# Gate stage of a layer kernel folded into its closing stage

### Which function is being tuned?

```python
xn = _layernorm(x)                      # x: 2 x 2048 x 256
s = attn(xn)                            # 16 heads, keys and values with relative positions, then Wo, bo
def attn(x):
    ...
    out = jnp.einsum('bhlr,bhrd->bhld', attn, V)
    out = out + jnp.einsum('bhlr,lrd->bhld', attn, rel_v)
    return out.transpose(0, 2, 1, 3).reshape(B, L, D) @ Wo.T + bo
def ffn(x):
    y1 = _ln(x + _mha(x, ...), ln1_g, ln1_b)
    y2 = _ln(y1 + _moe(y1, wg, w1, b1, w2, b2), ln2_g, ln2_b)   # 8 experts, top 1, capacity 512
    return y2
g = _silu(ffn(xn))                      # silu(z) = z * sigmoid(z)
x = x + s * g
```

### What does the change do?

- The gate stage is removed, with its DRAM tensor `gate_rows`. The routing stage stores the rows y1 to DRAM (`attended_rows`) instead; the factors and row numbers stay on chip to the end.
- The closing stage gathers the experts' rows itself (GpSimd, four gathers a chunk, those of the first four chunks ahead of its first addition) and loads y1. It normalises with a scale and a shift on ScalarE, and makes z * (1 + tanh(z/2)), with the factor 0.5 in the last operation.
- Its loads go through four buffers (`NBUF`) in place of two, and SyncE stores the results.
- `value_sums` is stored with 17 columns a head (`VW`) in place of 32.

```diff
+NBUF = 4
...
     tmp = sb("tmp", [P, NT])
     pp, pt = ps("pp", n), ps("pt", n)
     s_cst, s_v, s_exp, s_hot, s_cum, s_sc = sem("c_cst"), sem("c_steps"), sem("c_exp"), sem("c_hot"), sem("c_cum"), sem("c_scattered")
-    s_slot = sem("c_slots")
+    s_slot, s_kept = sem("c_slots"), sem("c_kept")
 
     with nc.Block() as block:
         @block.sync
         def _(sp):
             sp.dma_start(cst[:], ins["consts"]).then_inc(s_cst, 16)
+            sp.dma_start(dr["y1"].rearrange("(t p) n -> p t n", p=P), y1_all[:]).then_inc(s_kept, 16)
+            sp.wait_ge(s_kept, 16)
 
         @block.scalar
         def _(act):
...
-def phase_gate(nc, ins, dr, sem, sb, ps):
...
-    pvt = sb("pvt", [P, 2 * P])
+    pvt = sb("pvt", [P, HH, VW])
...
-                nc.scalar.activation(pvt[:], tps[:, 0:2].rearrange("p q l -> p (q l)"), ACT.Copy).then_inc(S["pvt"], 1)
+                nc.scalar.activation(pvt[:], tps[:, 0:2].rearrange("p q (c v) -> p (q c) v", v=VP)[:, :, 0:VW], ACT.Copy).then_inc(S["pvt"], 1)
...
-                pool.dma_start(dr["pv"][ds(gg, 1)].rearrange("g p n -> p (g n)"), pvt[:]).then_inc(otout, 16)
+                pool.dma_start(dr["pv"][ds(gg, 1)].rearrange("g p n -> p (g n)"), pvt[:].rearrange("p h v -> p (h v)")).then_inc(otout, 16)
...
-    pv, rel = sb("pv6", [P, 2, CH, 2, HH, VP]), sb("rel6", [P, 2, CH, 2, HH, DK])
+    pv, rel = sb("pv6", [P, NBUF, CH, 2, HH, VW]), sb("rel6", [P, NBUF, CH, 2, HH, DK])
+    x, y1, z = sb("x6", [P, NBUF, CH, D]), sb("y16", [P, NBUF, CH, D]), sb("z6", [P, NBUF, CH, D])
     num = sb("num6", [P, 2, CH, 2, HH, DK])
     rden = sb("rden6", [P, 2, CH, 2, HH])
     oT = sb("oT6", [P, 2, 2, CH * P])
-    x, g, y = sb("x6", [P, 2, CH, D]), sb("g6", [P, 2, CH, D]), sb("y6", [P, 2, CH, D])
+    stat, mv = sb("stat6", [P, CH, 6]), sb("mv6", [P, CH, 2])
+    std, rstd, shift = sb("std6", [P, CH]), sb("rstd6", [P, CH]), sb("shift6", [P, CH])
+    gz, y = sb("gz6", [P, 2, CH, D]), sb("y6", [P, 2, CH, D])
     pp = ps("p6", [P, CH, 512])
     tp = ps("t6", [P, 2, CH * P])
-    S = {n: sem("g_" + n) for n in "weights load0 load1 added normed turned evac proj post store0 store1".split()}
-    xv, gv, ov = (t.rearrange("(c a p) n -> p c a n", a=CH, p=P) for t in (ins["x"], dr["g"], ins["out"]))
+    S = {n: sem("g_" + n) for n in (
+        "weights load0 load1 load2 load3 gathered0 gathered1 gathered2 gathered3 added normed turned evac proj "
+        "z stats aggr eps std rstd n0 n1 n2 tanh gz post store0 store1").split()}
+    xv, yv, ov = (t.rearrange("(c a p) n -> p c a n", a=CH, p=P) for t in (ins["x"], dr["y1"], ins["out"]))
 
     with nc.Block() as block:
         @block.sync
         def _(sp):
+            sp.dma_start(ident[:], ins["consts"][:, C_ID:C_ID + P]).then_inc(S["weights"], 16)
             sp.dma_start(wo[:], ins["woAT"].rearrange("(k p) n -> p k n", p=P)).then_inc(S["weights"], 16)
-            sp.dma_start(bo[:], ins["boA"].partition_broadcast(P)).then_inc(S["weights"], 16)
-            sp.dma_start(ident[:], ins["consts"][:, C_ID:C_ID + P]).then_inc(S["weights"], 16)
-            for ch in range(NCH):
-                u = ch % 2
-                if ch >= 2:
-                    sp.wait_ge(S["post"], 3 * (ch - 1))
+            for t, n in ((bo, "boA"), (g2, "g2"), (b2, "b2ln")):
+                sp.dma_start(t[:], ins[n].partition_broadcast(P)).then_inc(S["weights"], 16)
+
+            def load(ch):
+                u = ch % NBUF
                 b, i0 = ch // 4, (ch % 4) * CH
+                sp.dma_start(y1[:, u], yv[:, ch]).then_inc(S[f"load{u}"], 16)
                 for half in range(2):
                     r = (2 * b + half) * NI + i0
+                    sp.dma_start(rel[:, u, :, half].rearrange("p a h d -> p a (h d)"), dr["rel"][r:r + CH].rearrange("g p n -> p g n")).then_inc(S[f"load{u}"], 16)
                     sp.dma_start(pv[:, u, :, half].rearrange("p a h d -> p a (h d)"), dr["pv"][r:r + CH].rearrange("g p n -> p g n")).then_inc(S[f"load{u}"], 16)
-                    sp.dma_start(rel[:, u, :, half].rearrange("p a h d -> p a (h d)"), dr["rel"][r:r + CH].rearrange("g p n -> p g n")).then_inc(S[f"load{u}"], 16)
                 sp.dma_start(x[:, u], xv[:, ch]).then_inc(S[f"load{u}"], 16)
-                sp.dma_start(g[:, u], gv[:, ch]).then_inc(S[f"load{u}"], 16)
+
+            for ch in range(NBUF):
+                load(ch)
+            for ch in range(NCH):
+                sp.wait_ge(S["post"], 3 * ch + 3)
+                sp.dma_start(ov[:, ch], y[:, ch % 2]).then_inc(S[f"store{ch % 2}"], 16)
+                if ch + NBUF < NCH:
+                    load(ch + NBUF)
+            for u in range(2):
+                sp.wait_ge(S[f"store{u}"], 16 * (NCH // 2))
 
         @block.gpsimd
         def _(pool):
+            def gather(ch):
+                for a in range(CH):
+                    t = ch * CH + a
+                    nc.gpsimd.indirect_dma_start(z[:, ch % NBUF, a, :], None, dr["yexp"],
+                                                 bass.IndirectOffsetOnAxis(ap=back_u[:, t:t + 1], axis=0)).then_inc(S[f"gathered{ch % NBUF}"], 16)
+
+            for ch in range(NBUF):
+                gather(ch)
             for ch in range(NCH):
-                u = ch % 2
-                pool.wait_ge(S[f"load{u}"], 96 * (ch // 2 + 1))
+                u = ch % NBUF
+                pool.wait_ge(S[f"load{u}"], 96 * (ch // NBUF + 1))
                 if ch >= 2:
                     pool.wait_ge(S["turned"], 2 * (ch - 1))
-                nc.gpsimd.tensor_tensor(num[:, u].rearrange("p a f h d -> p (a f h) d"),
+                nc.gpsimd.tensor_tensor(num[:, ch % 2].rearrange("p a f h d -> p (a f h) d"),
                                         pv[:, u].rearrange("p a f h d -> p (a f h) d")[:, :, 0:DK],
                                         rel[:, u].rearrange("p a f h d -> p (a f h) d"), ALU.add).then_inc(S["added"], 1)
+                if 0 < ch <= NCH - NBUF:
+                    pool.wait_ge(S["gz"], ch)
+                    gather(ch - 1 + NBUF)
 
         @block.tensor
         def _(pe):
-            pe.wait_ge(S["weights"], 48)
+            pe.wait_ge(S["weights"], 80)
 
             def turn(ch):
                 u = ch % 2
...
 
         @block.vector
         def _(dve):
-            dve.wait_ge(S["weights"], 48)
-
-            def normalise(ch):
-                u = ch % 2
+            dve.wait_ge(S["weights"], 80)
+
+            def statistics(ch):
+                u = ch % NBUF
+                dve.wait_ge(S[f"load{u}"], 96 * (ch // NBUF + 1))
+                dve.wait_ge(S[f"gathered{u}"], 64 * (ch // NBUF + 1))
+                for a in range(CH):
+                    t = ch * CH + a
+                    nc.vector.scalar_tensor_tensor(z[:, u, a, :], z[:, u, a, :], gate[:, t:t + 1], y1[:, u, a, :],
+                                                   ALU.mult, ALU.add).then_inc(S["z"], 1)
+                for a in range(CH):
+                    dve.wait_ge(S["z"], CH * ch + a + 1)
+                    nc.vector.bn_stats(stat[:, a, :], z[:, u, a, :]).then_inc(S["stats"], 1)
+                for a in range(CH):
+                    dve.wait_ge(S["stats"], CH * ch + a + 1)
+                    nc.vector.bn_aggr(mv[:, a, :], stat[:, a, :]).then_inc(S["aggr"], 1)
+                dve.wait_ge(S["aggr"], CH * ch + CH)
+                nc.vector.tensor_scalar(std[:], mv[:, :, 1], EPS, None, ALU.add).then_inc(S["eps"], 1)
+
+            def spread(ch):
+                dve.wait_ge(S["std"], ch + 1)
+                if ch:
+                    dve.wait_ge(S["n0"], CH * ch)
+                nc.vector.reciprocal(rstd[:], std[:]).then_inc(S["rstd"], 1)
+                dve.wait_ge(S["rstd"], 2 * ch + 1)
+                nc.vector.scalar_tensor_tensor(shift[:], mv[:, :, 0], -1.0, rstd[:], ALU.mult, ALU.mult).then_inc(S["rstd"], 1)
+
+            def attended(ch):
+                u = ch % NBUF
                 dve.wait_ge(S["added"], ch + 1)
-                nc.vector.reciprocal(rden[:, u].rearrange("p a f h -> p (a f h)").unsqueeze(2),
+                nc.vector.reciprocal(rden[:, ch % 2].rearrange("p a f h -> p (a f h)").unsqueeze(2),
                                      pv[:, u].rearrange("p a f h d -> p (a f h) d")[:, :, DK:DK + 1]).then_inc(S["normed"], 1)
                 dve.wait_ge(S["normed"], 2 * ch + 1)
-                flat = num[:, u].rearrange("p a f h d -> p (a f h) d")
-                nc.vector.tensor_tensor(flat, flat, rden[:, u].rearrange("p a f h -> p (a f h)").unsqueeze(2).to_broadcast([P, CH * 2 * HH, DK]),
+                flat = num[:, ch % 2].rearrange("p a f h d -> p (a f h) d")
+                nc.vector.tensor_tensor(flat, flat, rden[:, ch % 2].rearrange("p a f h -> p (a f h)").unsqueeze(2).to_broadcast([P, CH * 2 * HH, DK]),
                                         ALU.mult).then_inc(S["normed"], 1)
 
-            normalise(0)
-            for ch in range(NCH):
+            def affine(ch):
+                u = ch % NBUF
```

(89 more changed lines are left out.)

### Where does the old version spend its time?

One profiled execution on the slowest core, in us unless ns is written; L12 is line 12 of the kernel. 1 busy time (PEld: TensorE's weight loads), 2 busy tenths in 40 slices (PEclk: granted clock), 3 DMA queues, 4 the chain that ended last, 5 costly groups with the idle time before them and its releaser, 6 DMA issues. The chain is left out here.

```text
span 4160.8 us, 213517 instructions
## 1 busy us (share of the span) xinstructions
PE 3065.3 (74%) x89508; PEld 2537.3 (61%) x89508; DVE 3081.9 (74%) x3648; ACT 2272.8 (55%) x2665; POOL 815.9 (20%) x1300
## 2 busy tenths in 40 slices
PE   3775663602888888878888888888888789888623
PEld 1333442402677777767777766777777678777512
DVE  3665552195998888998888899888889998888612
ACT  1111220022777667777766677776667777666500
POOL 0112223120121122121122212211221221122210
PEclk9887776755899999999999999999999999999856
DMA  5665111214444444444444445444444444444243
GB/s 98 147 155 158 54 56 45 97 54 148 135 131 123 120 115 120 124 134 128 124 118 117 117 123 133 126 122 120 114 115 127 129 131 126 119 118 117 55 146 101
DMA packets 570024, 482.60 MB, mean 116 GB/s; under 512 B 204614, under 2 KB 437311, under 8 KB 568853
## 3 DMA queue, kind: packets, MB, share of 16 engines
q1 hardware_dynamic: 525974, 446.17, 39.5%
q0 software_dynamic: 38912, 19.01, 1.8%
q10 hardware_dynamic: 4224, 4.19, 0.3%
HBM read 394.07 MB, written 77.23 MB: 113 GB/s over the span
## 5 line engine op out<-in xcount | busy, mean ns | idle before, releaser
L1188 ACT ACTIVATE slots<-spp 128x1024 f32<-128x1024 f32 x1024 | 1049.0, 1026 | 813.2 <-PE spp L992 812.0
L1266 DVE TENSOR_TENSOR mxr<-mxr,slots 128x1024 f32<-128x1024 f32 x896 | 1092.4, 1219 | 252.2 <-ACT slots L1188 247.9
L1272 DVE TENSOR_TENSOR slots<-slots,mb 128x1024 f32<-128x1024 f32 x1024 | 1245.0, 1217 | 41.8 <-ACT mb L1199 37.9
L1192 ACT ACTIVATE slots<-slots 128x1024 f32<-128x1024 f32 x1024 | 1083.0, 1059 | 2.6 <-DVE slots L1272 2.1
L1247 POOL DMA_DIRECT2D relative_sums<-rsum x1024 | 576.7, 563 | 2456.2 <-DVE rsum L1293 2308.7
L992 PE MATMUL spp<-qst,kt 102*128 102x64 bf16 x16384 | 676.1, 195 | 244.5 <-DMA kt<-in_sel 196.4
L1001 PE MATMUL spp<-qbd,tks 128*128 128x64 f16 x23040 | 788.5, 192 | 66.7 <-issue 65.2
L1039 PE MATMUL pvps<-slots,vt 128*17 128x128 f32 x16384 | 649.1, 276 | 191.8 <-ACT slots L1192 82.5
L992 PEld LDWEIGHTS spp<-qst,kt 102*128 102x128 bf16 x16384 | 567.1, 99 | 350.5 <-issue 346.3
L1001 PEld LDWEIGHTS spp<-qbd,tks 128*128 128x128 f16 x23040 | 732.1, 97 | 77.4 <-issue 76.6
L1030 PE MATMUL ro<-tvs,slots 128*32 128x64 f32 x30720 | 578.1, 222 | 90.3 <-issue 76.8
(11 more groups left out here) (168 smaller groups left out, 2299.7 us busy)
## 6 DMA issues: line engine op xcount, KB each, us to landing
kt<-k_parts SPq DMA_DIRECT2D x1024, 192.0 KB
vt<-v_rows SPq DMA_DIRECT2D x1024, 68.0 KB, 2.5
qbd<-q_pair SPq DMA_DIRECT2D x128, 256.0 KB
kt<-in_sel SPq DMA_DIRECT2D x1024, 12.0 KB
relative_sums<-rsum POOLq DMA_DIRECT2D x1024, 4.0 KB, 2.4
v_rows<-vs SPq DMA_DIRECT2D x48, 272.0 KB, 3.6
q_parts<-part SPq DMA_DIRECT2D x96, 128.0 KB, 2.0
k_parts<-part SPq DMA_DIRECT2D x96, 128.0 KB, 2.0
```

The lines of the kernel that those rows point to most:

```text
L1188: nc.scalar.activation(slot(g2, SCORE[m]), spp[:, m % 2], ACT.Copy).then_inc(S["stored"], 1)
L1192: nc.scalar.activation(slot(g2, USE[m]), slot(g2, USE[m]), ACT.Exp).then_inc(S["prob"], 1)
L1266: nc.vector.tensor_tensor(mx[:], mx[:], slot(g2, SCORE[m]), ALU.max).then_inc(S["mxd"], 1)
L1272: nc.vector.tensor_tensor(tile, tile, mb[:, g2], ALU.subtract).then_inc(S["sub"], 1)
```

### What were the times without the change?

| | before |
|---|---|
| median of three runs | 4145.8 us (4144.83 to 4151.74) |
| profiled execution, its own time | 4162.49 us |
| its span in the trace | 4160.8 us |
| busy in the span: PE, DVE, ACT, POOL | 74%, 74%, 55%, 20% |
| granted TensorE clock over the span | 0.902 |
| stretch 815 to 960 us: PE, DVE busy | 0.00 us, 117.47 us |
| stretch 3975 to 4157 us: PE, DVE busy | 54.50 us, 41.47 us |
| same stretch: DMA share, GB/s | 0.35, 107 |

### What was expected?

It took the stages to run one after another, with VectorE the limit in the closing stage: 4145.8 - 158 (gate stage) - 35 (closing stage) + 3 (store of y1), about 3956 us, range 3934 to 3980 us.

### Did it help?

The kernel now needs 4.9% less time.

| | before | after |
|---|---|---|
| median | 4148.77 us (4 runs, 4144.83 to 4162.89) | 3953.31 us (4 runs, 3942.49 to 3958.51) |
| ratio, 95% interval | | 0.9505 (0.9485 to 0.9524) |
| span of the profiled execution | 4160.8 us | 3954.6 us |

A forecast was written before the change was run, and what follows sets the result against it.

The forecast's parts named there:

- 158 us from the timeline: Gate stage: in series and on the path in full, so removing it takes away 158 us.
- a chunk at 19 us: Closing stage with four buffers: about 14 us of VectorE's operations plus waits after the division make 19 us a chunk.
- VectorE's work: Closing stage, each chunk: eight wide operations, four gated additions, four statistics and 1.5 us of small ones, about 14 us.
- The start: Closing stage: sixteen gathers of about 1.0 us before the first addition make the first result some 15 us later.
- The store of y1: Routing stage: the store replacing the gate stage can run beside many small steps; 3 us allowed.
- The closing stage's gain: Closing stage: eight chunks at 8 us less, 64 us, less the later start and some waiting, gain about 35 us.
- some waiting: Closing stage: an unsized loss taken, with the later start, from the 64 us to leave about 35 us.
- VectorE becomes the limit: Closing stage: four buffers put loading beside computing, so VectorE sets the limit, with about 14 us of operations a chunk.
- The smaller stores and loads of the value sums: Value sums stored unpadded: claimed to save transfers off the path; no size given.

### Why the time came out near the forecast, and which steps were off

The main cause is that a stage in series is gone. The gate stage kept TensorE idle and nothing else could run beside it: from the last copy of the experts to the first transfer of attention there were 162.1 us before and 6.1 us after, 156.0 us of the 195.5 us gained. With that stage alone left out of the kernel before, and its rows replaced by rows of x, the time fell to 3985.4 us from 4149.2 us, a ratio of 0.9616 (0.9577 to 0.9655), 159 us by that ratio, and its closing stage stayed at 204 us, against 207. The forecast took 158 us from the timeline, from the first transfer of that stage to the first of the next; that step held.

The second cause is the closing stage, 207.2 us before and 168.1 us after although it now does the gate's work too. The forecast said that loads issued four chunks ahead would run beside the arithmetic, and it put a chunk at 19 us: 14 us of VectorE's work and 5 us of waiting behind the division, for the next chunk's transposes and the projection. Measured were 18.3 us: some 13.5 us of work and 4.8 us of waiting, in the order that the forecast named. In one steady chunk the division ended at 3859.91 us, the projection behind the transposes at 3866.60 us, and the bias addition followed at 3866.63 us. The forecast did not know that VectorE meets ScalarE's square root in between; 3.1 of the 4.8 us are spent there, but the projection ended later in each of the seven chunks that had these waits. That the buffers do it was shown by two in place of four: a chunk then took 27.9 us, the stage 226.6 us and the kernel 3997.6 us (ratio 0.9635, 0.9593 to 0.9676). Four buffers without the gate's work were not run, so what that work still costs in the closing stage is not shown.

Steps of the forecast that were off:

- The start. It forecast that sixteen gathers ahead of the first addition would put the first result some 15 us later. It came 10.9 us later (42.8 us after the stage's first transfer, against 31.9 us), and only 3.0 us of that were gathers: the first chunk's loads landed at 17.6 us, against 13.4 us before, GpSimd added at 20.6 us, when the last gather was out, and from there to the first result it took 22.2 us, against 18.5. With two buffers only eight gathers stood ahead, GpSimd then waited 6.6 us for the loads, and the first result came at 43.7 us, no sooner. The last of the first chunk's loads was issued at 8.0 us, against 5.7, with two more constants loaded ahead of it, and took 9.6 us to land, against 7.7; why it took longer was not settled.
- The store of y1, for which it allowed 3 us, cost nothing that can be seen: before the first scatter of the routing stage GpSimd had been idle for 26.13 us, against 26.15 us before.
- VectorE's work. The terms that it listed make 14.8 us, which it put at 14: it counted about eight wide operations of 1.22 us, and there are seven. The 1.5 us of small ones came from no row; one steady chunk has 1.4 us of them.
- The closing stage's gain, forecast at 35 us, was 39.1 us. The forecast took 8 us off each of eight chunks, 64 us, and took from it the start's 15 us and "some waiting", which must be 14 us and has no row behind it. Measured from bias addition to bias addition, six chunks gained 8.9 us each, 53.2 us, the step to the last one took 3.3 us longer (8.4 us, against 5.1), and the start 10.9 us. So two chunks were counted that bring nothing, and the unexplained 14 us made up for them: that the sum came so close was in part luck.

"VectorE becomes the limit" was true only in part, as the waits that the forecast itself counted show. With the gate made by Exp and a reciprocal, 7.3 us more of VectorE's time a chunk, a chunk took 21.5 us in place of 18.3, and the stage 28.5 us more, not 58: over half of the added work fell into waits that were there. So the cheaper gate is worth 28.5 us of the closing stage in these two traces, 11 to 19 us by the kernels' times (3964.7 against 3953.3 us; ratios 0.9551 and 0.9505, with intervals that overlap). The reciprocal alone had 6.55 us in every chunk of the stage that is gone.

The smaller stores and loads of the value sums bring nothing that the kernel's time shows: with the padded ones put back the kernel took 3948.0 us, ratio 0.9511 (0.9479 to 0.9544), against 3953.3 us and 0.9505 (0.9485 to 0.9524). The closing stage was 4.1 us longer with them, in one trace of each. The 8 us by which attention is shorter in the trace of after are less than its variation: with code that differs at most in that store it took 2948 to 2977 us in six traces. The longest is the one with the gate stage ahead of it; whether that stage lengthens attention a little was not settled.

### What carries over to other kernels?

A stage that all engines enter and leave together, and in which one engine does most of the work, costs its full length; here its work found room in a later stage where that engine had waited for transfers. When an engine's order takes the next chunk's input ahead of this chunk's result, two buffers can act like one (27.2 and 27.9 us a chunk here, against 18.3 us with four; three were not run): count which result frees which buffer, and give it the chunks that the order looks ahead plus those that a transfer needs. Work added to such a pipeline costs only what the waits of the engine cannot take up (3.2 of 7.3 us here), so read the waits of one steady chunk before an operation is made cheaper, and of two waits in a row the one that ends last.

### What did the runs show of the hardware that was not expected?

An operation of GpSimd can hold VectorE up. The pairs below, all from the trace of after, stand in order of time: an addition of GpSimd (once two of them, one behind the other) and the operation of VectorE that met it.

```profile
3829.03 2.19 POOL L1321 TENSOR_TENSOR num<-pv,rel 128x1024 f32<-128x1024 f32 x1
...
3830.61 1.70 DVE L1414 TENSOR_TENSOR y<-y,gz 128x1024 f32<-128x1024 f32 x1
...
3884.20 4.30 POOL L1321 TENSOR_TENSOR num<-pv,rel 128x1024 f32<-128x1024 f32 x2
...
3885.51 4.09 DVE L1414 TENSOR_TENSOR y<-y,gz 128x1024 f32<-128x1024 f32 x1
...
3901.83 2.18 POOL L1321 TENSOR_TENSOR num<-pv,rel 128x1024 f32<-128x1024 f32 x1 [13.32 <-DMA x<-in_x]
...
3902.77 1.26 DVE L1382 SCALAR_TENSOR_TENSOR shift<-mv,rstd 128x4 f32<-128x4 f32 x1
```

The shift, of four elements a partition, otherwise takes 0.16 us; here it took 1.26 us and ended at 3904.03 us, when GpSimd's addition had ended at 3904.01 us. In the first chunk the addition of epsilon took 1.94 us, not 0.17, and ended at 3809.32 us, beside an addition that ended at 3809.29 us. The product with the gate took 1.70 us, not 1.22, and 4.09 us beside the two additions; both times it ended 1.1 us after GpSimd, so it did nearly all of its work behind the addition. The bias addition, which reads PSUM and one tile of SBUF, took 1.22 to 1.23 us each time in that trace, also at 3866.63 us beside an addition that ran from 3866.03 to 3868.24 us. The mean of the product rose to 1669 ns over the stage, as the groups of VectorE in the closing stage of after show:

```profile
L1414 DVE TENSOR_TENSOR y<-y,gz 128x1024 f32<-128x1024 f32 x8 | 13.4, 1669 | 0.3
...
L1411 DVE TENSOR_TENSOR y<-p,boA 128x1024 f32<-128x1024 f32 x8 | 9.8, 1224 | 12.1 <-PE p L1352 12.1
```

With the first product of the affine step (mean 1.44 us, otherwise 1.22), the addition of epsilon (0.39, otherwise 0.17) and the shift (0.30, otherwise 0.16), each eight times, these holds come to some 8 us of VectorE's time in the closing stage.

The Trainium skill (SBUF — State Buffer, "SBUF: two separate sides") calls the interface that VectorE and GpSimd share an exclusive lock, which whoever starts first holds for the whole instruction, VectorE among others when it reads two inputs from SBUF. The trace agrees: in all six holds GpSimd's addition had started first, the held operations with two inputs from SBUF end with the addition or run on after it, and the one with an input from PSUM goes on undisturbed. The addition of epsilon was held with one input from SBUF.
